# Pre-layernorm attention and mixture of experts on 8 cores: parameters in three transfers, the early half's experts placed among the attention

## What was changed

All parameters but the expert weights come in three packed transfers on ScalarE's queue, while SyncE's queue begins with the four chunks of x alone; biases that were broadcast by the DMA are laid out on all partitions by the host. The masks' source is loaded only after the last chunk of x, and the expert weights are issued behind the early half's rows of keys. `OVERLAP` is now True: the early half's 16 hidden units may come before the attention has ended, with silu(a) = a/2 * (1 + tanh(a/2)), Tanh being in the table of Exp, and two VectorE operations in place of one. The single banks are 6, 5 and 4 in place of 6, the exponentials' scores hold one bank pair at a time in place of two, the fillers' thresholds are higher, `SAME_SHAPE` is 0.3 in place of 1.5, and the bias table is another. `COPIED`, which was empty, is gone.

```diff
-PAIRS, SINGLES, LATE_SINGLES = (0, 2, 4), (6,), (6, 5, 4, 3, 2, 1, 0)
-MAX_PAIRS, EXP_PAIRS, UP_BANKS = 1, 2, 3
-BUSY_FROM = {"pe": 5.8, "act": 4.3, "dve": 3.1, "pool": 4.5, "sp": 16.0}
+PAIRS, SINGLES, LATE_SINGLES = (0, 2, 4), (6, 5, 4), (6, 5, 4, 3, 2, 1, 0)
+MAX_PAIRS, EXP_PAIRS, UP_BANKS = 1, 1, 3
+BUSY_FROM = {"pe": 5.8, "act": 4.3, "dve": 3.1, "pool": 4.5, "sp": 3.0}
-OVERLAP = False
+OVERLAP = True
+TANH_UNITS = EXPERTS * KH if OVERLAP else 0
-TOPLESS_SINGLES = (6, 5, 4)
+TOPLESS_SINGLES = (6, 5, 4, 3, 2)
-SAME_SHAPE = 1.5
+SAME_SHAPE = 0.3
+EXPERTS_AFTER_ROWS = True
-WARM_AREA, WARM_WINDOW, WARM_COLUMNS = 4100, 3.4, 256
+WARM_AREA, FILL_AREA, WARM_WINDOW, WARM_COLUMNS = 4500, 5200, 3.4, 256
+    add(("hidden",), "pool", 0.75, 2.0, [("x_in", NC - 1)], -4)
+    add(("masks",), "sp", 4.2, 3.0, [("hidden",)], -4)
+    for n in range(3):
+        add(("experts", n), "sp", 0.5, 6.0 + 2.5 * n, [("place", 0, 2, 1)] if EXPERTS_AFTER_ROWS else [("masks",)], (-3, n))
-            add(("silu", u), "act", 0.31, 0.15, [("up", u)] + ([("finish" if (u - UP_RING) // KH < EXPERTS and OVERLAP else "hid", u - UP_RING)]
+            add(("silu", u), "act", 0.31, 0.15, [("up", u)] + ([("hid", u - UP_RING)]
-            add(("hid", u), "dve", 0.34, 0.1, [("silu", u)] + ([("down", m - 2)] if k == 0 and m >= 2 else []),
+            add(("hid", u), "dve", 0.75 if h == 0 and OVERLAP else 0.34, 0.1, [("silu", u)] + ([("down", m - 2)] if k == 0 and m >= 2 else []),
-                if e == "pe" and sum(a for at, a in heat if at > now - WARM_WINDOW) < WARM_AREA:
+                if e == "pe" and sum(a for at, a in heat if at > now - WARM_WINDOW) < (FILL_AREA if qk_left else WARM_AREA):
...
-                load_x(0)
-                sp.dma_start(mats_s[:, 0:3, :], mats[:, 0:3, :]).then_inc(sem("mix_weights_loaded"), 16)
-                load_x(1)
-                sp.dma_start(mats_s[:, 3:4, :], mats[:, 3:4, :]).then_inc(sem("mix_out_loaded"), 16)
-                load_x(2)
-                load_x(3)
-                sp.dma_start(mats_s[:, 4:8, :], mats[:, 4:8, :]).then_inc(sem("head_weights_loaded"), 16)
-                sp.dma_start(fbo_r[:, :], rows[1].partition_broadcast(P)).then_inc(sem("fbo_loaded"), 16)
-                for n, w in enumerate((w1, w2)):
-                    sp.dma_start(w_s[n][:, :, :], w).then_inc(sem("expert_weights_loaded"), 16)
-                sp.dma_start(gate_s[:, :], gate_w).then_inc(sem("gate_loaded"), 16)
-                sp.dma_start(w3_s[:, :, :, :], w3).then_inc(sem("down_loaded"), 16)
+                for c in range(NC):
+                    load_x(c)
+
+                def load_experts(n):
+
+                    sp.wait_ge(x_in[NC - 1], 16)
+                    if n < 2:
+                        sp.dma_start(w_s[n][:, :, :], (w1, w2)[n]).then_inc(sem(f"w{n + 1}_loaded"), 16)
+                    else:
+                        sp.dma_start(w3_s[:, :, :, :], w3).then_inc(sem("down_loaded"), 16)
...
-                g_.dma_start(hidden_bf[:, :], hidden_rows).then_inc(sem("hidden_rows_loaded"), 16)
+                def load_hidden():
+                    pool.wait_ge(x_in[NC - 1], 16)
+                    g_.dma_start(hidden_bf[:, :], hidden_rows).then_inc(sem("hidden_rows_loaded"), 16)
...
+                    if u < TANH_UNITS:
+
+                        dst = hid[m % 2][:, k, :]
+                        v.scalar_tensor_tensor(dst, silu[u % UP_RING], 1.0, bank(("up", u))[:, 0:HALF], ALU.add, ALU.mult)\
+                            .then_inc(sem("half_hid_done"), 1)
+                        dve.wait_ge(sem("half_hid_done"), u + 1)
+                        v.scalar_tensor_tensor(dst, dst, 0.5, bank(("up", u))[:, HALF:2 * HALF], ALU.mult, ALU.mult)\
+                            .then_inc(sem("hid_done"), 1)
+                        return
...
-                act.dma_start(cols[:, :], vectors).then_inc(sem("vectors_loaded"), 16)
-                act.dma_start(bo_r[:, :], rows[0].partition_broadcast(P)).then_inc(sem("bo_loaded"), 16)
+                act.dma_start(mix_s[:, :], mix_params).then_inc(sem("mix_params_loaded"), 16)
+                act.dma_start(out_s[:, :], out_params).then_inc(sem("out_params_loaded"), 16)
+                act.dma_start(head_s[:, :], head_params).then_inc(sem("head_params_loaded"), 16)
...
+                    if u < TANH_UNITS:
+
+                        a.activation(silu[u % UP_RING], bank(("up", u))[:, 0:HALF], ACT.Tanh, scale=0.5)\
+                            .then_inc(sem("silu_done"), 1)
+                        return
                     a.activation(silu[u % UP_RING], bank(("up", u))[:, 0:HALF], ACT.Silu).then_inc(sem("silu_done"), 1)
```

More of the change, by code:

```diff
@@ L78 @@
              for pair in ((BOTH,) if W * (t + 1) - at < BANK else range(HH_GROUP))]
[L79 to L82, removed]
 POOL_BANKS = 7
-PAIRS, SINGLES, LATE_SINGLES = (0, 2, 4), (6,), (6, 5, 4, 3, 2, 1, 0)
-MAX_PAIRS, EXP_PAIRS, UP_BANKS = 1, 2, 3
-FIRST_EXPS_WAIT_FOR = NB
-ARRIVALS = {("x_in", 0): 3.1, ("x_in", 1): 6.0, ("x_in", 2): 7.6, ("x_in", 3): 9.0, ("mix_w",): 6.0, ("mix_v",): 7.0,
-            ("bo_in",): 8.0, ("head_w",): 12.0, ("vectors_in",): 6.0, ("w_in",): 20.0, ("fbo_in",): 15.0}
-BUSY_FROM = {"pe": 5.8, "act": 4.3, "dve": 3.1, "pool": 4.5, "sp": 16.0}
+PAIRS, SINGLES, LATE_SINGLES = (0, 2, 4), (6, 5, 4), (6, 5, 4, 3, 2, 1, 0)
+MAX_PAIRS, EXP_PAIRS, UP_BANKS = 1, 1, 3
+ARRIVALS = {("x_in", 0): 3.2, ("x_in", 1): 5.5, ("x_in", 2): 7.0, ("x_in", 3): 8.5, ("mix_w",): 6.5, ("mix_v",): 8.0,
+            ("bo_in",): 8.0, ("head_w",): 12.0, ("vectors_in",): 6.5, ("w_in",): 20.0, ("fbo_in",): 12.0}
+BUSY_FROM = {"pe": 5.8, "act": 4.3, "dve": 3.1, "pool": 4.5, "sp": 3.0}
 PLACED_BY = {(0, 0): "act", (0, 1): "sp", (1, 0): "act", (1, 1): "sp"}
-OVERLAP = False
+OVERLAP = True
+TANH_UNITS = EXPERTS * KH if OVERLAP else 0
 SILU_RANK, HID_RANK = (4,), 1
@@ L102 @@
 TABLE_US = 1.3
[L103 to L123, removed]
@@ new lines @@
+TABLE = {"ab": (-3, -0.3, -0.3), "attT": (2, 1.5), "att_turn": (6, -2), "clear": (-0.7, 0, 0.3, 2),
+         "coeff": (-3, 1.5, 6), "combine": (0.7, 2), "ctx": (3, -6, 0, 0.3, -3, 0.7, 0, -0.3), "down": (3, 6),
+         "exp": (3, 0, 1.5, 3, -6, -0.3, -2, -0.3), "experts": (1.5, -2, 0.7), "exponential": (0.7, 2, 6, 0.3),
+         "gap": (-3, 0.3), "gate": (2, 1.5), "gating0": (-0.7,), "gating1": (0.3, 3), "gating2": (2, -0.7),
+         "hid": (0, -3), "hidden": (6,), "hzT": (-0.7,), "hz_turn": (-0.3, 3),
+         "join": (-2, -6, 0, -2, 0, 0.3, -6, 3), "keep": (3, -0.3, -1.5, -0.3, 0, -0.3, 0, 0.7), "logits": (3,),
+         "make_x1": (-3, -0.7), "masks": (-3,), "max": (-0.7, -2, 0, -1.5, -0.7, 2, -6, 0.3),
+         "mix": (-0.7, -3, 0.3, -0.3), "mix_out": (-6, -6, 0, -1.5), "mom_x": (0.7, 3, -0.7, -6),
+         "mom_x1": (6, 0, 0.3, 1.5), "move": (-0.3,), "norm": (-6, -0.7), "norm_x": (-0.7, -1.5, -2, -6),
+         "norm_x1": (0.3, 0, 6), "ones": (0.3,), "part1": (-1.5, 1.5, 0, 2), "part2": (0.3, -2, 0.7, -1.5),
+         "part3": (-2, -1.5, 0, -2), "place": (-3, -1.5), "power": (-1.5, 0.7, -0.3, -6, 3, 3, 3),
+         "pv": (0, 1.5, 0.3, 3, -1.5, -1.5, -3), "qk": (0, 0.7, 0, 3), "ranks": (-0.3,),
+         "recip": (-0.7, 2, 6, 0, 1.5, -3, 0, -0.7), "resid": (-6, 0.7), "residual": (6, 0.3, -3, 2),
+         "rests": (-6, 0, 6, -6), "root": (0.3, -1.5), "rows": (-1.5, -0.3, 0.3, 2, -6, 1.5, 6, 6),
+         "rr": (3, 1.5, -0.7, -6), "rs0": (0, -1.5, -0.7), "rstd1": (-0.3,),
+         "scale": (-1.5, 1.5, 0, 2, -0.3, 3, 0.3), "scale_shift": (1.5, 6, 6, 0.3), "silu": (-6, -6),
+         "split": (0.7, -2), "square_sum": (0, 0, 2, 1.5), "squares": (-0.7, -3, 0, -6),
+         "top": (3, 3, -3, 0, 0.7, 0, -1.5, 1.5), "triangles": (-0.3,), "turn": (0.7, 0, -1.5, -0.3),
+         "turn2": (2, 0, -2, -1.5), "turn_ctx": (6, -0.7, -0.3, 2, 3, 6, 0, 3),
+         "turn_max": (-0.3, -0.7, 2, 0, 6, -6, -0.7), "turned": (-3, -3, -0.7, 3), "up": (2, 3),
+         "v2": (1.5, 0.7, -6, 1.5), "vb": (2, 0, 3), "vop": (-1.5, 0, 1.5), "vproj": (-1.5, -0.7, -0.3, 6),
+         "whead": (0, 3), "wo": (6, -2),
+         "wrest": (3, 1.5, 0, -0.7, -1.5, -3, -0.7, 2, -0.3, 0, 0, -3, 0, -1.5, -6, -3), "xbo": (3, -6, 0.7, -6)}
@@ L127 @@
 GAP_STEPS = 8
-WARM_AREA, WARM_WINDOW, WARM_COLUMNS = 4100, 3.4, 256
+WARM_AREA, FILL_AREA, WARM_WINDOW, WARM_COLUMNS = 4500, 5200, 3.4, 256
 def part_of(u):
-    if u[0] in ("max", "top", "copy"):
+    if u[0] in ("max", "top"):
         return next(c for c, (g, lo, hi) in enumerate(CONTEXTS) if g == u[1] and lo <= u[2] * P < hi)
@@ L215, in plan @@
         for q in range(HEAD_PIECES):
-            add(("whead", n, q), "act", 0.1 + 1.8 / HEAD_PIECES, 0.1, [("w_in",)], (WHEAD_RANK, n * HEAD_PIECES + q))
+            add(("whead", n, q), "act", 0.1 + 1.8 / HEAD_PIECES, 0.1, [("experts", n)], (WHEAD_RANK, n * HEAD_PIECES + q))
     for c, (g, lo, hi) in enumerate(CONTEXTS):
```

(90 more changed lines are left out.)

## The program it belongs to

```python
# x: (4, 1024, 128) f32; 16 heads of 8; 8 experts with HID = 256, the best 2 of each token
def attn_ref(x, Wq, bq, Wk, bk, Wv, bv, Wo, bo):          # no sum over the sequence
    q = exp(-square(x @ Wq + bq) * 0.5); k = exp(-square(x @ Wk + bk) * 0.5)
    v = x @ Wv + bv
    return (sum(q * k, axis=head_dim, keepdims=True) * v) @ Wo + bo
def ffn_ref(x, ...):
    h = layernorm(x, ln1_scale, ln1_shift)
    x = x + causal_softmax_attention(h, wq, wk, wv, wo, bo)
    h = layernorm(x, ln2_scale, ln2_shift)
    p1, p2 = softmax(top_k(h @ gate_w, 2))                # weight of each expert
    g = silu(h @ w1[e]) * (h @ w2[e])
    return x + sum_e weight[e] * (g @ w3[e])
x = x + attn_ref(_layernorm(x), ...)
x = x + ffn_ref(_layernorm(x), ...)
```

## The kernel as it stood

| | before |
|---|---|
| time, median of 3 runs | 149.51 us (148.8 to 149.82) |
| profiled execution, its own time | 149.86 us |
| its span on the slowest core (core 6) | 148.1 us; the cores' spans are 141.9 to 148.1 us |
| mean granted clock, by core | 0.950 to 1.000 |
| busy PE / DVE / ACT / POOL | 128.5 / 106.3 / 79.0 / 41.5 us |
| expert weights `w_s<-w` | 3 transfers of 1024 KB, 11.0 us to landing |
| `xs<-x` | 4 transfers of 128 KB, 8.9 us to landing |
| DMA rate in slices of 3.7 us from the start | 81, 38, 198, 326, 381, 253, 127, 12 GB/s |

### One profiled run, no edit

The page is one execution under the profiler, slowest core; times in us unless marked ns, Lnnn a source line. Parts: engine busy times, 40 slices in busy tenths (PEclk is TensorE's granted clock), DMA queues, the critical chain, the costliest instruction groups (busy, mean ns, idle before and its releaser), DMA issues.

```text
span 148.1 us, 3669 instructions; the slowest of 8 cores (141.9 to 148.1 us)
## 1 busy us (share of the span) xinstructions
PE 128.5 (87%) x1360; PEld 88.3 (60%) x1360; DVE 106.3 (72%) x285; ACT 79.0 (53%) x150; POOL 41.5 (28%) x74
## 2 busy tenths in 40 slices
PE   6951998957857989999899799999999999999992
PEld 2530776836433344445345244363699999999991
DVE  1319668862799988998989999727068888666562
ACT  5840357846552544675673875989943433422430
POOL 6708612499999980000000100001001010000000
PEclk9996599999999789999999999999999999999999
DMA  3789998057653300000000000000000000000001
GB/s 81 38 198 326 381 253 127 12 148 175 159 152 79 76 1 6 0 4 1 0 5 0 4 3 0 4 1 7 0 0 4 0 4 0 21 15 7 0 0 35
DMA packets 8209, 8.63 MB, mean 58 GB/s; under 512 B 1264, under 2 KB 7408, under 8 KB 7808
## 3 DMA queue, kind: packets, MB, share of 16 engines
q1 hardware_dynamic: 6144, 7.44, 19.2%
q10 hardware_dynamic: 2016, 0.86, 3.8%
q0 software_dynamic: 32, 0.10, 0.4%
HBM read 4.53 MB, written 0.26 MB: 32 GB/s over the span
## 4 chain that ended last, share of the span: by engine, by line
PE 61%; DVE 15%; DMA 8%; ACT 7%; issue 4%; ACTq 2%; SPq 1%; DVEq 0%
PE ps L1271 16%; DVE part_max L792 12%; PE ps L1217 11%; PE ps L1284 10%; PE ps L1196 7%; DMA xs<-x 6%; PE ps L1154 5%; ACT probs L1028 4%; DMA qop<-qp 2%; ACTq L552 2%; PE ps L1084 2%; PE ps L1180 1%; PE ps L1090 1%; PE ps L1096 1%; PE ps L1085 1%
## 5 line engine op out<-in xcount | busy, mean ns | idle before, releaser
L792 DVE TENSOR_REDUCE part_max<-ps 128x2 f32<-128x1024 f32 (+1 forms) x40 | 47.2, 1212 | 3.0 <-PE ps L1163 2.0
L1028 ACT ACTIVATE probs<-ps 128x1024 f32<-128x1024 f32 (+3 forms) x48 | 37.4, 818 | 19.8 <-PE ps L1204 16.4
L1217 PE MATMUL ps<-probs,vop 128*32 128x256 f32 (+3 forms) x384 | 24.4, 342 | 0.0
L1055 ACT ACTIVATE kp<-ps 128x256 f32<-128x256 f32 x32 | 12.3, 384 | 22.6 <-PE ps L1271 22.6
L927 DVE TENSOR_TENSOR kr<-ps,kp 128x256 f32<-128x256 f32 x32 | 13.4, 423 | 12.5 <-ACT kp L1055 12.4
L1154 PE MATMUL ps<-kop,qop 64*128 64x512 bf16 (+1 forms) x96 | 16.1, 356 | 4.2 <-DVE part_max L792 2.6
L1271 PE MATMUL ps<-h_head,w_head 128*128 128x256 f32 x64 | 19.6, 306 | 0.0
L1271 PE MATMUL ps<-h_head,w_rest 128*128 128x256 f32 x64 | 18.1, 282 | 0.0
L1271 PE MATMUL ps<-h_rest,w_head 128*128 128x256 f32 x64 | 18.0, 282 | 0.0
L1196 PE MATMUL ps<-qop,kop 64*128 64x256 bf16 (+3 forms) x192 | 15.8, 247 | 2.6 <-ACT probs L1028 1.3
L1284 PE MATMUL ps<-w_s,kr 128*128 128x128 f32 x128 | 17.0, 276 | 0.0
(11 more groups left out here) (128 smaller groups left out, 200.7 us busy)
## 6 DMA issues: line engine op xcount, KB each, us to landing
w_s<-w SPq DMA_DIRECT2D x3, 1024.0 KB, 11.0
kop<-kp SPq DMA_DIRECT2D x12, 128.0 KB, 2.8
qop<-qp ACTq DMA_DIRECT2D x12, 64.0 KB, 3.1
xs<-x SPq DMA_DIRECT2D x4, 128.0 KB, 8.9
kop<-hidden_bf SPq DMA_DIRECT2D x2, 256.0 KB, 12.2
mats_s<-mats SPq DMA_DIRECT2D x1, 256.0 KB, 8.5
qop<-hidden_bf SPq DMA_DIRECT2D x4, 64.0 KB, 12.5
yo<-y SPq DMA_DIRECT2D x2, 128.0 KB, 2.5
```

Source lines behind the costliest of these rows:

```text
L792: v.tensor_reduce(part_max[g][:, :, which, t, at // BANK], scores.rearrange("p s (i k) -> p s i k", i=heads), X, ALU.max)\
L1028: a.activation(probs[n % NB][:, :, 0:w].rearrange("p (s i) q -> p s i q", s=SIDES), bank_pair(("exp", n))[:, :, 0:HH_GROUP * w].rearrange( ...
L1055: a.activation(silu[u % UP_RING], bank(("up", u))[:, 0:HALF], ACT.Silu).then_inc(sem("silu_done"), 1)
L1217: last = t_.matmul(pvb[32 * i:32 * (i + 1), lo:hi], vop[:, j, g * HG + i, :], probs[n % NB][:, i % SIDES * HH_GROUP + i // SIDES, 0:hi - l ...
```

## A guess before measuring

Bounds in turn: input arrival until about 38 us, VectorE with TensorE close behind, TensorE alone from 104 us. Sum: 149.5 - 6 (start) - 1 (middle) = 142.5 us, range 138 to 148.5.

## Timing with the edit

Run time went up by 1.7%.

The change makes the kernel slower: 152.16 us, median of 4 runs (151.51 to 152.46), beside 149.66 us for the kernel before (148.80 to 150.18). The ratio is 1.0167, with a 95% interval of 1.0108 to 1.0226. The profiled execution took 152.1 us; its slowest core is core 6 again, with a span of 150.4 us (before 148.1), and the cores' spans are 147.7 to 150.4 us.

What follows compares the result with a forecast made beforehand.

Steps and rivals of the forecast that it cites:

- that of the start: Until about 38 us, where inputs arrive: moving transfers away brings x and first weights by 6 to 8 us, gaining 6 us.
- 5 us of standing: At the start, TensorE's waiting for x, which the change was to take away: about 5 us.
- 1 us of slow projections: At the start, projections run at the low granted clock, which the change was to save: about 1 us.
- The middle: Between 60 and 100 us: early experts fill TensorE's 2.7 us of idle time, for 1 us of net gain.
- The strongest way to the other side: VectorE's extra 6.8 us among the maxima and the single bank pair stretch attention 7 to 8 us: 151 us.

## Looking back

### Why the prediction was wrong

The prediction was 142.5 us (range 138 to 148.5), with 0.84 on faster; the kernel became 1.7% slower, 152.16 us.

**The main cause.** The change issues 3 MB of expert weights at 29.8 us, ahead of the late half's keys and of the first rows of maxima. In the kernel after, the 2 KB transfer with these rows, issued at 40.14 us, lasts 9.67 us, and TensorE stands 7.53 us for it (4.1 to 7.5 us on the eight cores); in the kernel before nothing waits for it by more than 0.4 us. With only the three weight transfers moved ahead of the masks, at 8.6 us, the stand is gone and the kernel took 148.88 us, 0.9939 of the kernel before, where the kernel after is at 1.0167. With one of the three transfers (1 MB) moved behind the second group of rows of maxima it took 150.34 us.

**The step that failed** is that of the start. The prediction said that the change "takes 3 MB of expert weights, the masks and the short transfers away from these microseconds" and counted 6 us of gain on the path. It priced the place that the bytes leave, and not the place that they go to. Behind the early half's keys they meet a chain in which every link is a transfer or waits for one: maxima, 2 KB through the DMA, exponentials. On the median core the section from the first row maximum to the first scores of the exponentials grew from 9.0 to 14.3 us, 5.3 us, of which the prediction had nothing. In the kernel before the weights are issued at 7.3 to 9.9 us and keep the DMA engines, with the masks, 0.99 busy from 10 to 20 us; in the kernel after the share there is 0.45, and from 40 to 50 us the engines are full (1.11 as the profile counts). An earlier start could not make up for it: cores with the first maximum at 33.1 and at 36.8 us had the first scores of the exponentials at 49.2 and 50.3 us.

**The gain was also mis-sized.** The prediction took 5 us of standing and 1 us of slow projections off the path. Chunk 1 of x was projected 4.33 us earlier on the slowest core (10.63 us in place of 14.96), close to the 5 us that the prediction took. But core 6 before was the worst core: on the median core the first maximum came 2.4 us earlier (33.85 in place of 36.25 us), and on the latest core 1.3 us (36.8 in place of 38.1 us). The same holds of the projection itself: it started at 12.07 to 14.96 us on the eight cores before and at 10.34 to 10.96 us after, 2.5 us earlier by the medians. The 6 us were read from one core as though every core had them to win.

**The middle had a wrong step too, at little cost.** The prediction had early experts fill TensorE's 2.7 us of idle time between 60 and 100 us, for 1 us of net gain. They could not: their first projections started at 98.2 to 100.9 us on the eight cores. They overlapped only the end of the attention, up to 111.7 us on core 6, and there TensorE had almost nothing to fill: it was busy for 29.90 of the 30 us from 100 to 130 us before, and for 30.00 after. Any gain is small. From the first exponentials' scores to the end the median core took 99.6 us before, 100.2 us after, 100.5 us with the overlap switched off and 99.3 us with the weights moved ahead of the masks. With the overlap switched off the kernel was at 1.0255, with it at 1.0167, and the intervals overlap.

**The strongest way to the other side was the wrong one, and 151 us came near by chance.** It was VectorE's second operation in each early hidden unit, with a single bank pair for the exponentials. With one of the two operations left out (which computes something else) the kernel took 152.50 us, ratio 1.0172, no less than with both. Those operations started at 99.8 us or later on every core, not among the bulk of the maxima. The single bank pair was not varied by itself, but with it, and with the weights moved ahead of the masks, the part from the first exponentials' scores to the end took 99.3 us, no more than the 99.6 us of the kernel before with two pairs.

**Order in the queue or share of the engines.** With the same weights issued at the same point from ScalarE's queue, the 2 KB transfer still lasted 6.28 us on core 6 and the kernel took 153.59 us. But it was issued 2.2 us later there. Counted from the issue of the first weight transfer, it had landed after 19.7 us on the median core, and after 19.6 us with the weights in its own queue. So a queue apart gained nothing that shows, and what counts is that all queues share the 16 DMA engines. The Trainium skill, "DMA: Bandwidth & Descriptors", section "Queues, rings and completion order", has each DMA engine go round its queues by the packet; by that rule a short transfer in a queue that still has keys in front of it waits for those keys at a reduced rate. The 6.28 us behind keys and masks alone fit that.

**What stays open.** With the weights ahead of the masks and the masks' source loaded first of all, the kernel reached 0.9874 of the kernel before, the best of these runs, but in its trace four cores have their first maximum some 4 us later than the other four (36.0 to 37.4 us, 31.7 to 33.0 us). What separates the cores at the start was not found.

### What to carry to other kernels

A large transfer that is moved off a crowded start must be priced where it lands: list which small transfers on the path are issued within its duration behind it, on any queue, and add its remaining time to them. A load that nothing needs soon belongs where the DMA engines are busy and no chain hangs on them, or where they idle; a third of the bytes put behind the first rows gave back 2.4 of 5.3 us. And a gain that is read from the slowest core's trace should be checked on the other cores, since the next slowest sets the time. Work that is to fill idle time must be able to start ahead of it: ask when its inputs are there.

### What the runs showed of the hardware

A transfer of 2 KB took 9.67 us behind 3 MB and the keys in its own queue, and 6.28 us when the 3 MB were in another queue; but from the issue of the 3 MB to its landing it was 19.6 and 19.7 us on the median core, so the other queue brought it no earlier.

After TensorE's stand its clock was low. It idled from 42.5 to 50.0 us; the granted clock was then 0.50 from 50 to 54 us, which is the 1.2 GHz of its two levels, and 0.64 from 54 to 57 us, and 8 matmuls of 256 columns (L1227) took 1.08 us at 51.93 where the same group takes 0.57 us at 65.14 us in that chain. The kernel before, without such a stand, had a dip as well: 0.61 from 50 to 54 us, with 1.08 us for the same group at 51.04 us, and 1.00 from 54 to 57 us. So little of the dip is shown to be owed to the change.
